# A fused layernorm, attention and FFN kernel: five engine schedules and the prologue reordered

**Profile.** One profiled execution on the slowest core, in us unless ns is written; L12 is line 12 of the kernel. 1 busy time (PEld: TensorE's weight loads), 2 busy tenths in 40 slices (PEclk: granted clock), 3 DMA queues, 4 the chain that ended last, 5 costly groups with the idle time before them and its releaser, 6 DMA issues.

```text
span 1327.6 us, 27075 instructions
## 1 busy us (share of the span) xinstructions
PE 1188.2 (89%) x7456; PEld 1042.1 (78%) x7456; DVE 992.0 (75%) x2804; ACT 898.4 (68%) x3329; POOL 744.6 (56%) x1000
## 2 busy tenths in 40 slices
PE   4568888888989999999999999999999999999997
PEld 3457767767878888888888778888888878888886
DVE  5468787655878887776788896777688887788874
ACT  4346566656877766776777776776777776777763
POOL 5546676744766545673655644665556554565541
PEclk8879889998999999999999999999999999999999
DMA  5453413432332323244232213235321312222111
GB/s 161 139 184 128 136 60 125 148 126 86 112 110 70 104 97 102 83 129 137 70 96 64 88 57 103 89 112 151 89 96 57 97 56 58 84 74 83 31 48 33
DMA packets 82913, 128.50 MB, mean 97 GB/s; under 512 B 6480, under 2 KB 53072, under 8 KB 77904
## 3 DMA queue, kind: packets, MB, share of 16 engines
q1 hardware_dynamic: 82768, 126.77, 29.8%
HBM read 89.00 MB, written 37.75 MB: 95 GB/s over the span
## 4 chain that ended last, share of the span: by engine, by line
POOL 48%; issue 36%; PE 6%; DVE 4%; DMA 2%; SPq 1%; ACT 1%; POOLq 0%; DVEq 0%; ACTq 0%
POOL probs L1274 18%; POOL rope_a L1250 11%; POOL q_scale L1237 8%; POOL gate_t L1286 3%; POOL wo_sb L1216 2%; POOL gate_t L1284 1%; POOL k_rot L1266 1%; POOL k_rot L1258 1%; POOL k_rstd L1244 1%; PE bank_t L584 1%; POOL wq_sb L1216 1%; POOL w_stage L1278 1%; DVE probs L785 1%; DMA wq_raw<-in_wq 1%; DVE pT_lo L801 1%
## 5 line engine op out<-in xcount | busy, mean ns | idle before, releaser
L1274 POOL TENSOR_SCALAR probs<-probs,inv_sum 128x512 f32<-128x512 f32 (+3 forms) x512 | 262.9, 532 | 514.9 <-DVE inv_sum L794 514.9
L1087 ACT ACTIVATE probs<-probs,exp_bias 128x128 f32<-128x128 f32 (+3 forms) x512 | 285.4, 564 | 12.0 <-DVE exp_bias L785 11.9
L785 DVE CUSTOM_DVE_ANT_0 probs<-bank_s,maskf,q_scale 128x256 f32<-128x256 f32 (+3 forms) x512 | 259.5, 543 | 9.1 <-DMA v_last<-probs 7.0
L801 DVE TENSOR_TENSOR pT_lo<-bank_t,pT_hi 128x384 fp32r<-128x384 f32 (+2 forms) x512 | 226.0, 452 | 42.6 <-ACT pT_hi L1102 39.0
L1069 ACT ACTIVATE bank_q<-bank_q 128x128 f32<-128x128 f32 x512 | 135.6, 265 | 171.6 <-DVE rope_b L721 171.6
L584 PE MATMUL bank_t<-idf,probs 128*128 128x128 f32 x1280 | 227.9, 276 | 22.9 <-DVE pT_lo L801 22.5
L1102 ACT ACTIVATE pT_hi<-bank_t 128x384 fp32r<-128x384 f32 (+2 forms) x512 | 200.3, 408 | 26.7 <-PE bank_t L584 26.2
L584 PEld LDWEIGHTS bank_t<-idf,probs 128*128 128x128 f32 x1280 | 159.8, 142 | 64.7 <-issue 29.9
L1250 POOL TENSOR_TENSOR rope_a<-rope_a,rope_b 128x512 f32<-128x512 f32 x128 | 168.1, 1314 | 7.4 <-DVE rope_b L721 7.4
L621 PE MATMUL bank_y<-wo_sb,oT_hi 128*128 128x256 f32 x512 | 156.8, 306 | 3.0 <-DVE oT_lo L808 3.0
L459 PE MATMUL bank_o<-pT_hi,v_cur 128*128 128x512 f32 (+2 forms) x384 | 142.3, 370 | 17.9 <-DVE stage_lo L842 10.5
(11 more groups left out here) (149 smaller groups left out, 2936.1 us busy)
## 6 DMA issues: line engine op xcount, KB each, us to landing
wq_sb<-wq_split SPq DMA_DIRECT2D x24, 1024.0 KB, 5.4
wo_sb<-wo_split SPq DMA_DIRECT2D x96, 256.0 KB, 2.6
kt_ring<-kt_split SPq DMA_DIRECT2D x16, 512.0 KB, 3.4
wq_split<-wq_sb SPq DMA_DIRECT2D x8, 1024.0 KB, 4.9
wo_split<-wo_sb SPq DMA_DIRECT2D x32, 256.0 KB, 2.0
v_cur<-v_split SPq DMA_DIRECT2D x16, 384.0 KB, 3.0
wkv<-wkv_split SPq DMA_DIRECT2D x6, 1024.0 KB, 5.9
wq_raw<-in_wq SPq DMA_DIRECT2D x8, 512.0 KB, 5.5
```

Source lines behind the costliest of these rows:

```text
L785: dve.tensor_tensor_reduce(probs[:, r, tri(i)], bank_s[i % 2][:, 0:w], maskf[:, S - w:S], scale=q_scale[:, q % 2, i, n % 4:n % 4 + 1], sca ...
L801: dve.tensor_tensor(p_blocks(pT_lo, r, i, w), bank_t[i % 2][:, 0:w * P].rearrange("p (j t) -> p j t", t=P), p_blocks(pT_hi, r, i, w).bitca ...
L1087: act.activation(p, p, ACT.Exp, bias=exp_bias[:, n % 2, i:i + 1], scale=-1.0, accum_out=row_sum[:, n % 2, i:i + 1]).then_inc(exp_done[i], 1)
L1274: pool.tensor_scalar(p, p, inv_sum[:, n % 2, i:i + 1], 1.0, ALU.mult, ALU.mult).then_inc(probs_ready[i], 1)
```

**Old kernel.**

| | us |
|---|---|
| median of 3 runs | 1330.72 |
| the profiled execution, its own time | 1329.37 |
| span of its trace | 1327.6 |
| PE (TensorE) busy | 1188.2 (89%) |
| DVE (VectorE) busy | 992.0 (75%) |
| ACT (ScalarE) busy | 898.4 (68%) |
| POOL (GpSimd) busy | 744.6 (56%) |

**Reference program.**

```python
# x: (4, 512, 256); 32 query heads, 4 key/value heads, head size 128
def attn(xn):
    q = rms_norm((xn @ Wq).reshape(b, s, 32, 128), q_norm_w)
    k = rms_norm((xn @ Wk).reshape(b, s, 4, 128), k_norm_w)
    v = (xn @ Wv).reshape(b, s, 4, 128)
    q, k = rope(q), rope(k)                      # over heads-first layouts
    scores = causal(q @ k.T * 128 ** -0.5)       # 8 query heads share one k, v
    return (softmax(scores) @ v).reshape(b, s, 4096) @ Wo

def ffn(xn):                                     # operands rounded to e4m3
    return _qdot(gelu(_qdot(xn, w_gating[0])) * _qdot(xn, w_gating[1]), w_linear)

xn = layernorm(x)
out = x + attn(xn) + ffn(xn)
```

**Modification.** The order of work inside the step is new on all five queues (TensorE, VectorE, ScalarE, GpSimd, SyncE), and an operation may sit whole steps earlier or later in its queue than before; the loops run from step -3 to 3 past the last. The FFN weight rounding goes over 18 steps (`wf_at`) where it took one per step. The prologue gives every K unit and every Q unit of batch 0 a PSUM bank of its own, with T and V reusing the K banks. The K scale is multiplied in by VectorE within the rotation, so GpSimd's four scale operations per K unit and, in batch 0, ScalarE's copy of K out of PSUM go away; the rotation now waits for the scale's power. The splitting of Wk moves from GpSimd to VectorE. SyncE's loads and stores of the prologue have a new order, and the stores of the split weights of batch 0 are spread over steps.

```diff
+    FIRST, MORE = -3, 3
+
+
+
+    prologue = [("L", 0, 0), ("L", 0, 1)] + [(kind, 0, i) for kind in "KTV" for i in range(NB)]
...
+    wf_at = {3 * i // 2: i for i in range(NWF)}
...
-        first_banks = [bank_o, bank_t[0], bank_t[1], bank_s[0], bank_s[1]]
+
+        kv0_banks = [bank_o, bank_t[0], bank_t[1], bank_s[0]]
+        q0_banks = [bank_q, bank_y[0], bank_y[1], bank_s[1]]
 
         def slot_bank(s):
-            i = order[s]
-            return first_banks[i % 5] if i < len(prologue) else bank_o
+            if order[s] >= len(prologue):
+                return bank_o
+            return q0_banks[s[2]] if s[0] == "L" else kv0_banks[s[2]]
+
+        def q_bank(u):
+            return q0_banks[u] if u < 4 else bank_q
...
+            load_x0()
+            load_cos()
+            load_ident()
+            load_wk0()
+            load_sin()
+            load_k_norm()
+            load_q_norm()
+            load_wq(0)
+            load_wv0()
+            load_wf(1)
+            load_wf(0)
+            store_slot(staged[0])
+            load_wq(1)
+            store_slot(staged[1])
+            store_slot(staged[2])
+            store_slot(staged[3])
+            store_slot(staged[4])
+            load_mask()
+            load_kt(0)
+            store_slot(staged[6])
+            store_slot(staged[7])
+            store_slot(staged[5])
             load_x(1)
-            load_x(2)
-            load_wq(1)
-            sp.wait_ge(wk_lo_done, CC)
-            sp.wait_ge(wv_lo_done, CC)
-            load_wf(0)
-            load_wf(1)
-            for s in staged[:5]:
-                store_slot(s)
-            load_kt(0)
-            for s in staged[5:8]:
-                store_slot(s)
             load_v(0)
...
+            def body(t):
+                load_wo(t - 3)
+                load_wq_at(t - 2)
+                store_wq_at(t - 3)
+                load_wv_at(t - 2)
+                load_wf_at(t - 3)
+                store_out_at(t - 2)
+                load_v_at(t - 1)
+                store_first_wk(t - 1)
+                store_wo(t - 3)
+                store_slot_at(t - 1)
+                load_x_at(t - 3)
+                store_first_wv(t + 3)
+                store_first_wq(t + 3)
+                load_wk_at(t + 1)
+                load_x2(t + 3)
+                load_kt_at(t + 2)
+
+            for t in range(FIRST, NSTEP + MORE):
...
-                    pe.wait_ge(k_scaled, NB * b + i + 1)
+                    pe.wait_ge(k_added, NB * b + i + 1)
...
-                if u > 0:
+                if u < 2:
+                    pe.wait_ge(slot_hi, u + 1)
+                    pe.wait_ge(slot_lo, u + 1)
+                if u >= 4:
...
             slot(("L", 0, 0), 0)
             slot(("L", 0, 1), 0)
             slot(("K", 0, 0), 0)
+            slot(("K", 0, 1), 0)
             q_proj(0)
-            slot(("K", 0, 1), 0)
+            slot(("K", 0, 2), 0)
+            slot(("K", 0, 3), 0)
             slot(("T", 0, 0), 0)
+            q_proj(1)
             q_transposes(0)
-            q_proj(1)
-            slot(("K", 0, 2), 0)
+            q_proj(2)
             slot(("T", 0, 1), 0)
             q_transposes(1)
-            q_proj(2)
-            slot(("K", 0, 3), 0)
+            q_proj(3)
             slot(("T", 0, 2), 0)
             q_transposes(2)
-            q_proj(3)
+            slot(("T", 0, 3), 0)
             slot(("V", 0, 0), 0)
-            slot(("T", 0, 3), 0)
-            q_transposes(3)
             slot(("V", 0, 1), 0)
             slot(("V", 0, 2), 0)
             slot(("V", 0, 3), 0)
+            q_transposes(3)
 
             def body(t):
-                q_proj(t + 4)
-                scores(t, 1)
-                scores(t, 0)
-                weighted_values(t - 3, t)
-                transposes(t - 1, 0)
-                scores(t, 2)
-                scores(t, 3)
-                transposes(t - 1, 1)
-                q_transposes(t + 4)
-                extra(t)
-                transposes(t - 1, 2)
-                out_proj(t - 3)
-                transposes(t - 1, 3)
-
-            for t in range(NSTEP):
+                transposes(t, 1)
+                at_unit(q_transposes, t + 5)
+                scores(t + 1, 2)
+                slot_at(t + 1)
+                out_proj(t - 2)
+                transposes(t, 2)
+                at_unit(q_proj, t + 6)
+                scores(t + 2, 1)
+                transposes(t, 3)
+                weighted_values(t - 1)
+                scores(t + 2, 0)
+                transposes(t + 1, 0)
+                scores(t + 2, 3)
+
+            for t in range(FIRST, NSTEP + MORE):
...
-            def k_rotate(b, c, parts):
+            def k_rotate(b, c, part):
                 m = NB * b + c
-                if parts[0] == 0:
+                if part == 0:
                     if m == 0:
                         dve.wait_ge(tables_made, 2)
-                    dve.wait_ge(slot_hi, order["K", b, c] + 1)
+                    dve.wait_ge(k_pow, m + 1)
                     if m > 0:
                         dve.wait_ge(k_added, m)
-                for part in parts:
-                    i = rotate(k_a, k_b, k_row[:], ck[:, c], sk[:, c], part)
-                if parts[-1] == 2:
+                src = heads_of(kv0_banks[c]) if b == 0 else k_row[:]
+                dst, tab = (k_a, ck) if part == 0 else (k_b, sk)
+                for h in range(KV):
+                    i = dve.scalar_tensor_tensor(dst[:, h * D:(h + 1) * D], src[:, h], k_rstd[:, h:h + 1], tab[:, c], ALU.mult, ALU.mult)
+                if part == 1:
...
-                    dve.wait_ge(stage0_out[0], 16 * 5)
-                    dve.wait_ge(stage0_out[3], 16 * 3)
+                    for a in range(4):
+                        dve.wait_ge(stage0_out[a], 16 * sum(stage_dmas(s) for s in staged[a:8:4]))
...
             def body(t):
-                q_rotate(t + 4)
+                pT_low(t - 2, 1)
+                centre_at(t, 0)
+                layernorm(t + 1, 0)
+                act_first_at(t - 3, 0)
+                add_batch_at(t - 4)
+                act_second_at(t - 4, 1)
+                wf_exponent_at(t)
+                centre_at(t, 1)
+                slot_low(at_step.get(t - 1))
+                pT_low(t - 2, 2)
+                inverse(t - 1)
+                at_unit(q_rotate, t + 4)
                 masked_min(t, 1)
+                pT_low(t - 2, 3)
+                act_second_at(t - 4, 2)
+                act_first_at(t - 3, 1)
+                wf_round_at(t - 1)
+                layernorm(t + 1, 1)
                 masked_min(t, 0)
-                pT_low(t - 2, 3)
-                extra(t, 0)
                 oT_low(t - 3)
+                k_mean_square_at(t - 1)
+                k_rotate_at(t - 2, 0)
+                layernorm(t + 1, 2)
+                act_first_at(t - 3, 2)
+                masked_min(t, 3)
+                act_second_at(t - 3, 0)
+                at_unit(q_mean_square, t + 4)
+                k_rotate_at(t - 2, 1)
                 pT_low(t - 1, 0)
-                extra(t, 1)
+                at_unit(q_low, t + 4)
                 masked_min(t, 2)
-                masked_min(t, 3)
-                q_low(t + 4)
-                pT_low(t - 1, 1)
-                pT_low(t - 1, 2)
-                q_mean_square(t + 4)
-                slot_low(at_step.get(t))
-                extra(t, 2)
-                inverse(t)
-
-            for t in range(NSTEP):
+                wf_magic_at(t)
+
+            for t in range(FIRST, NSTEP + MORE):
...
             def body(t):
-                q_squares(t + 4)
-                oT_high(t - 3)
-                pT_high(t - 1, 0)
-                weights_high(t)
-                softmax_exp(t, 0)
-                q_high(t + 4)
-                softmax_exp(t, 1)
-                pT_high(t - 1, 1)
-                pT_high(t - 1, 2)
-                slot_high(at_step.get(t))
-                softmax_exp(t, 3)
-                softmax_exp(t, 2)
-                pT_high(t - 1, 3)
-                late(t)
-
-            for t in range(NSTEP):
+                softmax_exp(t + 1, 1)
+                gate_square_at(t)
+                wq_high_at(t)
+                pT_high(t, 0)
+                at_unit(q_high, t + 5)
+                pT_high(t, 1)
+                wo_high(t - 1)
+                softmax_exp(t + 1, 3)
+                slot_high(at_step.get(t + 1))
+                softmax_exp(t + 1, 0)
+                pT_high(t, 2)
+                softmax_exp(t + 1, 2)
+                gate_tanh_at(t)
+                k_squares_at(t + 1)
+                pT_high(t, 3)
+                at_unit(q_squares, t + 6)
+                oT_high(t - 1)
+
+            for t in range(FIRST, NSTEP + MORE):
...
 
             def q_add(u):
@@ -1255,16 +1427,11 @@
                 if m > 0:
                     s = ("T", b, c - 1) if c else ("T", b - 1, NB - 1)
                     pool.wait_ge(slot_ready, order[s] + 1)
```

(170 more changed lines are left out.)

338 lines of the change are left out of this document (177 added, 161 removed).

**Effect.** The kernel now needs 10.6% less time.

The kernel after takes 1190.28 us (median of 4 runs, 1189.67 to 1191.11) against 1331.22 us before in the same session: a ratio of 0.894, 95% interval 0.892 to 0.896, 141 us less. The prediction of 1288 us had the direction right and a third of the size.

The account below looks back on a forecast made before the run. The prediction took TensorE to bound the steps, so the gain had to come from its idle time: 12 us prologue + 22 us steps + 9 us between 62 and 300 us = 43 us, 1330.7 to 1288 us, range 1260 to 1317 us.

Parts of the forecast that it names:

- TensorE bounds the steps, so only its idle time can be had.: Steps, 300 to 1290 us: TensorE busy 937.4 of 990 us, so only 52.6 us of idle time can be had.
- The largest wait is for the added rotation, 31.0 us; part of it comes back.: Steps: TensorE's largest wait, 72 waits of 0.7 us at most; 22 us of the 52.6 idle taken back.
- The order on TensorE gives the rotation more time, and GpSimd's addition waits for less ahead of it.: Steps: block 3's four transposes replace block 2's shorter scores after the projection; GpSimd's add waits less; behind the 22 us.
- Between 62 and 300 us thinner rounding and moved stores give 9 us.: 62 to 300 us, clock at 0.89: thinner FFN rounding and moved stores give 9 of 48.0 us idle.
- A bank for each K and Q unit brings the first scores about 12 us earlier.: Prologue: projections run ahead, GpSimd loses Wk split and K scales; first scores, at 62.2 us, come about 12 us earlier.
- The rival of the prediction: Steps: five reordered queues cross, each of 128 steps pays 0.4 us more, 51 us, giving 1339 us; slower with 0.07.

**Why the prediction was right in direction and wrong in mechanism and size.**

The main cause of the 141 us is that the steps were not bound by TensorE. They were bound by rings of waits that ran from step to step through the in-order lists of several engines, and the new lists open these rings. All four computing engines' lists together, in the old kernel, give 1246.8 us, 86 us less, and with them a steady step takes 8.69 us, as in the new kernel (8.70), where it took 9.40. GpSimd's new list alone in the old kernel gives 1286.8 us, and TensorE's alone makes it slower, 1509.2 us. With GpSimd's step list alone put back into the new kernel it takes 1340.0 us, with TensorE's alone 1365.3 us, so both are needed and neither suffices. Both times are above the 1331 us of the kernel before: an old list among new ones makes longer rings, and these costs are not shares of the gain.

**"TensorE bounds the steps, so only its idle time can be had."** This step failed. It read 937 busy of 990 us as work, capped the steady gain at 52.6 us and took 22 of them. The page before contradicted it: the chain that ended last gave GpSimd 48% and TensorE 6%. One turn of the ring through GpSimd was 9.04 us: four normalisations 2.06, the Q power 0.98, the addition of the next Q unit 1.25, and 4.69 us over TensorE's Q transposes, ScalarE's Q copy and exponentials, and VectorE's inverse. The mean step went from 9.40 to 8.70 us, which is 0.70 x 103 = 72 us, more than all the idle time that the trace showed there. The busy share hides a part, because shown matmuls overlap: a 128x512 matmul is shown for 0.39 us while the next one starts 0.23 us after it.

```profile
701.36 0.39 PE L460 MATMUL bank_q<-wq_sb,xnT_hi 128*128 128x512 f32 x1
701.59 0.40 PE L461 MATMUL bank_q<-wq_sb,xnT_lo 128*128 128x512 f32 x1
```

By these rows a pause costs TensorE more than the hole that can be seen. From 300 us on a matmul was shown busy for 0.155 us on average before and 0.150 after. The Trainium skill, page "Perfetto Trace Analysis", section "Identifying the Most-Contended Engine", says that TensorE's matmul busy share is not a good measure of how close a kernel is to roofline, its upper limit; this case agrees: TensorE was 95% busy from 300 us on, and the step still fell by 0.70 us.

**"The largest wait is for the added rotation, 31.0 us; part of it comes back."** The wait was real but was the visible end of the ring, not its cost. Going round a ring, every engine waits a little, and TensorE only 0.4 us at a time. The real waiting stood with GpSimd, 416.5 us for the inverse, which looked harmless on an engine 56% busy. In the new kernel TensorE waits under 1 us in all between 300 and 1150 us.

**"The order on TensorE gives the rotation more time, and GpSimd's addition waits for less ahead of it."** The second half was right, and it is the ring through GpSimd; but it was priced by TensorE's visible waits. The first half was wrong. It took the scores of block 2, which leave the place between Q projection and Q transposes, for shorter than the four transposes of block 3 that come in. In the trace before they take 0.60 us from their start to the next one's (704.93 to 705.53) and the transposes 0.36 us (709.73 to 710.09), so the rotation gets 0.24 us less. And that order alone cost 175 us: it puts the scores of block 2 and the output projection between the Q transposes and the transposes of block 2, for which ScalarE then waits 177.0 us in 105 steps where it had waited 13.8 us, and the ring's part off GpSimd grew from 4.69 to 6.17 us. So the direction was right for half of its reason; that the other half did not turn it round is owed to the other lists.

With GpSimd's new list alone a second ring is seen, of 9.01 us: transposes of block 3, Q projection, VectorE's rotation and nearly its whole list down to the low part of block 1, and back to the transposes. The new TensorE list has the transposes of block 3 behind the projection, and with all four lists the step is 8.69 us. That it is TensorE's list that opens this ring is argued from the lists, not shown: no run adds it to GpSimd's alone, and putting it back into the new kernel closed mainly another ring, in which the scores of block 2 wait 66.8 us for VectorE's masked minimum of block 0, against 27.2 us for the low part of block 1.

**"Between 62 and 300 us thinner rounding and moved stores give 9 us."** Right place, wrong size. The stretch ahead of the 25th Q unit (one is added in each step) shrank by 67 us, with the prologue's part in it. The four lists take the 25th unit from 305 to 287 us. The K and V stores of batch 1 stood in SyncE's list behind the loads and stores of Wo, which wait for GpSimd's split in the same step, and in the kernel with the four lists ScalarE waited for them to land, up to 8.1 us at a time; issued first in the step, they take the 25th unit on to 267.6 us and the kernel from 1246.8 to 1218.9 us. The thinner rounding gave nothing: tried on top of these it made 1224.3 us of 1218.9. The granted clock of 62 to 300 us rose from 0.89 to 1.00, as TensorE's pauses closed. In the kernel before it was 0.62 from 62 to 80 us, 0.78 to 110 and 0.94 to 300. What the clock is worth by itself no run shows. The Trainium skill, page "TensorE: Matmul & The Clock Gate", section "What's actually happening", states that the clock is throttled by default and activity releases it; the traces agree, 80% busy at 0.89 and 96% at 1.00.

**"A bank for each K and Q unit brings the first scores about 12 us earlier."** Nearly right for the first scores, 9.3 us, from 62.2 to 52.9 us, but the prologue is worth more than this, and that was left out of the sum. The load of the third Wq block, which stood behind six large stores and landed at 81.6 us in the old order, where the chain of waits went through its 8.64 us, is issued at 60.95 instead of 72.9 us. The 8th Q unit is added at 103.5 us before and at 78.3 us after, and still at 99.8 us in the run with the four lists and the early stores.

**What stays open.** Between 1218.9 us, with the four lists and the early slot stores, and 1190.3 us are 29 us that no run took apart. By the traces they lie ahead of the 25th Q unit, which is added at 267.6 and at 238.1 us, and 21 of them are there by the 8th unit. In that stretch the chain of the slower run still goes through the old prologue's stores and 9.48 us of the late Wq load. This points to the prologue and SyncE's order in it, but it was not tested; the K scale in VectorE's rotation, which frees GpSimd of four operations, 1.41 us, in each K unit, and the finer places of batch work are not separated. VectorE's and ScalarE's lists were changed only together with the two others, so their own shares are not known. The rival of the prediction, that new crossings cost 0.4 us a step, did not come about in the whole; TensorE's list alone, at 1.5 us a step more, shows how real it was.

**What to carry to other kernels.**

Before capping a gain by the idle time of the busiest engine, look at the chain of waits over one steady step: when the same pieces of another engine repeat in it, compare the length of that turn with the step; where they are near, the busy engine's share says little. Then ask of each operation in the ring whether its engine's list really has to have it between two others; here four normalisations and a power stood in front of an addition that did not need them. Change the lists together, since of the two new lists tried alone here one made the kernel 47 us faster and the other 175 us slower. For the same reason a list put back alone shows that it is needed, and not what it is worth. Look in the issuing queue too for stores that stand behind waits of other data, and count not only when the first step starts but also what the prologue's late transfers hold up in the steps behind it.

**What the runs showed of the hardware.**

Nothing of the chip itself was unexpected but the size of one thing: shown busy time is no fixed property of the matmuls. With pauses of 0.43 us on average in 72 of 104 steps the same 7456 matmuls came out 4% above those without them (1188.2 and 1143.5 us), the lower clock of the first 300 us included; from 300 us on, at a granted clock of 0.99 and 1.00, it was 3% a matmul (0.155 and 0.150 us).
